# Moving one normalisation root, spreading eight padding writes and re-slotting two sequences in a linear-attention and mixture-of-experts layer on one Trainium2 core

## The chip, the cores and the metric

The kernel runs on one core of a Trainium2 chip. A core has five engines that each run their own instruction list in order and meet only at semaphores: TensorE (PE in the views; PEld is its weight load), VectorE (DVE), ScalarE (ACT), GpSimd (POOL) and SyncE (SP), which here only starts transfers. The metric is the device time of one execution in microseconds. A difference of about 0.2% (0.6 us) is what a measurement of this kernel can tell from no change.

## The reference

The input is 8 sequences of 512 tokens with 128 features. Each sequence goes through a linear attention with 16 heads, is added to its input and normalised; then every token is sent to the best 2 of 8 expert networks, and the result is added and normalised again.

```python
q, k, v = split(x @ w_qkv)                      # 16 heads of 8
q_proj, k_proj = elu1(q @ proj), elu1(k @ proj) # 32 features a head
attn = q_proj @ (k_proj^T v) / (q_proj . sum(k_proj) + 1e-8)
x = layernorm(x + attn @ w_out + b_out)
gate = l2norm(x @ Wp^T) @ l2norm(sim)^T / temperature
top_v, top_i = top_k(gate, 2);  p = softmax(top_v)
h = gelu(x @ W1[e] + b1[e]);    y = h @ W2[e] + b2[e]     # for the two experts e of a token
out = layernorm(x + p0 * y0 + p1 * y1)
```

## The kernel before

**The loop over sequences.** Iteration `s` (1 to 7) works on three sequences at once. For sequence `s` it makes keys, queries and their features (`keys`, `queries`, `exps`, `features`; VectorE's half of a feature is a 128x1024 instruction, L930). For `r = s - 1` it finishes attention and the first normalisation: `row_statistics` on VectorE ends with the variance `ve` (L964), `root_ln1` on GpSimd raises it to the power -1/2 (L374), `norm_rows` on VectorE writes the normalised rows `x2` (L968), and in the next iteration TensorE transposes them (`transpose_x2`, L620). For `q = s - 2` it does the routing: `gate` (L631), `square_norms` on ScalarE, `guard_norms` on VectorE (L973), `root_norm` on GpSimd (L378), then `top_two` on VectorE (L978 scores, up to L997 `member`, which marks the two chosen experts of each token), `rank` on TensorE (how many earlier tokens chose the same expert) and `place` on VectorE (the row in the expert's region).

**GpSimd's list.** For `o = s - 3` GpSimd issues eight scatters of 128 rows each (L393) to the experts' regions of `routed_rows` in DRAM: `first_choice` four, `second_choice` four, the latter after a small iota (L408). GpSimd executes in order, so a root stands behind every scatter that is written ahead of it. The order of one iteration is `first_choice(o)`, `root_norm(q)`, `second_choice(o)`, `root_ln1(r)`.

**The tile loop.** After the loop, 71 tiles of 128 routed rows go through the experts. Slot `i` of this loop transposes tile `i` (L716), multiplies tile `i-1` by W1 (`up`, L724) and tile `i-2` by W2 (`down`, L741); ScalarE does the gelu (L876); VectorE copies the transposed tile and the expert's W1 (`take_tile`, `take_w1`, L1219) and adds b2 (`take_y`, L1228); GpSimd scatters the 128 results (`scatter_y`, L416). Sequences 6 and 7 are not yet routed when this loop begins; the tables `PE_TAIL`, `ACT_TAIL` and `DVE_TAIL` say in which slot each engine does which of their leftover steps. Names end in the sequence: `top6` is `top_two(6)`, `rows7` is `norm_rows(7)`.

**Two lists of tiles.** Tiles 0 to 24 are cut from the first four sequences alone (`first_list`). Tiles 25 to 70 can be cut only when all eight are counted: `list_a` to `list_d` on VectorE. `list_a` also makes `pad_row` (L1064): after the last real row of each expert, 128 zero rows are written to DRAM, eight writes that SyncE issues (`write_pads`, L306 reads the row number, L307 starts the transfer). SyncE also loads the tiles (`load_tile`, L300 and L301), in order, one instruction list for both. A tile load waits for the scatter of the result that held its buffer, 16 tiles earlier; tile 25 also waits for the pads and all row scatters.

Of the kernel before, what the change touches and what calls it, by code (L numbers as in the profile page):

```python
# [15 lines left out]
def build_layer(nc, x, w_qkv, proj_matrix, w_out, b_out, wp, sim, temperature, w1, b1, w2, b2, out, comb_dram):  # L16
# [3 lines left out]
    P = 128  # L20
# [35 lines left out]
    def last_tile(s):  # L56
# [16 lines left out]
    with ExitStack() as ctx:  # L73
# [80 lines left out]
        member = sb("member", [P, T + 1, E], BF16)  # L154
# [127 lines left out]
        def _(sp):  # L282
# [20 lines left out]
            def write_pads():  # L303
                sp.wait_ge(s_pad_row, 1)
                for e in range(E):
                    row = sp.value_load(pad_row[0:1, e:e + 1], min_val=0, max_val=E * CAP - P)  # L306
                    sp.dma_start(xs_dram[bass.ds(row, P), :], pad_rows[:, :]).then_inc(s_pads, 16)  # L307
# [43 lines left out]
            for i in range(NT + 14):  # L351
                if i == PADS_AT:
                    write_pads()
# [17 lines left out]
        def _(pool):  # L371
# [80 lines left out]
            nc.gpsimd.memset(member[:, T, :], 0.0).then_inc(s_dest, 1)  # L452
# [53 lines left out]
        def _(pe):  # L506
# [128 lines left out]
            def rank(s):  # L635
                pe.wait_ge(s_member, s + 1)
# [108 lines left out]
            for i in range(NT + 2):  # L745
# [3 lines left out]
                if at == "gate6_den7":  # L749
# [3 lines left out]
                if at == "num7":  # L753
                    numerators(SEQS - 1)
                    expand(SEQS - 1)
# [20 lines left out]
        def _(act):  # L776
# [93 lines left out]
            load_table(ACT.Gelu)  # L870
# [17 lines left out]
            for i in range(NT + 14):  # L888
                at = ACT_TAIL.get(i)
                if at == "sums7":  # L890
                    take_sums(SEQS - 1)
                if at == "gate6_num7":
                    take_x2(SEQS - 2)
                    square_norms(SEQS - 2)
                    take_numerators(SEQS - 1)
# [19 lines left out]
        def _(dve):  # L915
# [59 lines left out]
            def top_two(s):  # L975
# [13 lines left out]
                for t in range(T):  # L989
# [7 lines left out]
                nc.vector.tensor_tensor(member[:, 0:T, :], chosen[:, :, 0, :], chosen[:, :, 1, :], ALU.add)\  # L997
                    .then_inc(s_member, 1)

# [280 lines left out]
            for i in range(NT + 14):  # L1280
                at = DVE_TAIL.get(i)
                if at == "invert7":
                    invert(SEQS - 1)
                if at == "guard6":
                    guard_norms(SEQS - 2)
                if at == "attn7_top6":
                    normalize_heads(SEQS - 1)
# [98 lines left out]
```

## Time and profile before

| | |
|---|---|
| median of 3 runs | 314.5 us (314.47 to 314.88) |
| the profiled execution | 314.68 us, of which 312.8 us is the span from the first to the last instruction |
| TensorE busy, mean granted clock | 279.2 us (89%), 0.959 |
| VectorE, ScalarE, GpSimd busy | 201.7, 192.4, 177.8 us |
| loop over sequences ends, tile loop begins | about 137.7 us (first tile transposed) |
| last tile transposed | 290.26 us |

TensorE's clock has two levels here: a granted clock of 1.0 is 2.4 GHz and 0.5 is 1.2 GHz. Idle time of an engine counts only where something that ends the execution waits for it.

### The profile page before, as it was taken

To read this page: it belongs to the slowest core of one execution; us is meant where nothing else is said; L and a number is where in the kernel's file an instruction comes from. 1 tells how busy PE (TensorE), PEld (TensorE's weight loads), DVE (VectorE), ACT (ScalarE), POOL (GpSimd) and SP (SyncE) were. 2 spreads that over 40 slices of the span, in tenths; PEclk is the share of its full clock that TensorE was granted. 3 is DMA by queue.
4 is the path that set the end of the run, shared out by engine and by line. 5 is a ranking of instruction groups with operands and counts; after the bars stand their busy time and mean duration, and the time that the engine had idled before them with its cause. 6 is when DMAs were issued, how large, how long until landed. Compare 5 with 4: busy or idle time off the path is not lost.

```text
span 312.8 us, 9098 instructions
## 1 busy us (share of the span) xinstructions
PE 279.2 (89%) x2702; PEld 249.7 (80%) x2702; DVE 201.7 (64%) x770; ACT 192.4 (61%) x518; POOL 177.8 (57%) x204
## 2 busy tenths in 40 slices
PE   5999999999989898959999959999999999999700
PEld 3787878777868777747999949999999999999700
DVE  1596659576858797574766654444444588888871
ACT  3488595957757666852466524556666655777842
POOL 2500121775757676766577777777555547666640
PEclk9999999999999999996999997999999999999955
DMA  5990100120201010331111233333312634554140
GB/s 150 337 290 10 35 3 36 35 71 28 71 26 37 26 38 29 87 98 61 37 46 44 80 108 102 95 96 112 89 53 54 208 100 145 165 173 135 60 168 34
DMA packets 23556, 27.93 MB, mean 89 GB/s; under 512 B 4250, under 2 KB 16584, under 8 KB 23510
## 3 DMA queue, kind: packets, MB, share of 16 engines
q1 hardware_dynamic: 19190, 18.82, 20.7%
q0 software_dynamic: 4320, 8.53, 8.1%
q8 instruction: 24, 0.39, 0.5%
q14 instruction: 22, 0.18, 0.2%
HBM read 16.17 MB, written 11.62 MB: 89 GB/s over the span
## 4 chain that ended last, share of the span: by engine, by line
PE 29%; DVE 9%; issue 6%; DVEq 3%; SPq 3%; DMA 2%; POOL 1%; ACT 1%; POOLq 0%; ACTq 0%
PE pair L724 13%; PE bank L741 6%; PE pair L741 5%; DVEq L1213 3%; DVE z L1245 2%; DVE z L1239 2%; DVE w_t L1219 2%; PE pair L716 2%; SPq L306 1%; DVE st L1251 1%; SPq L307 1%; PE bank L631 1%; DVE y_sb L1228 1%; DVE xtT L1207 1%; DMA yb<-expert_rows 1%
## 5 line engine op out<-in xcount | busy, mean ns | idle before, releaser
L876 ACT ACTIVATE h<-pair,w_t 128x128 f32<-128x128 f32 x284 | 81.2, 369 | 55.8 <-PE pair L724 54.2
L416 POOL DMA_INDIRECT expert_rows<-y_sb,xt x71 | 72.1, 1016 | 39.8 <-DVE y_sb L1228 27.6
L393 POOL DMA_INDIRECT routed_rows<-x,slot_of x64 | 71.2, 1112 | 37.9 <-issue 31.4
L724 PE MATMUL pair<-xtT,w_t 128*128 128x128 f32 x568 | 77.5, 280 | 0.9 <-DVE w_t L1219 0.8
L724 PEld LDWEIGHTS pair<-xtT,w_t 128*128 128x128 f32 x568 | 70.6, 195 | 2.1 <-DVE w_t L1219 1.7
L1219 DVE COPY w_t<-w_sb 128x516 f32 x71 | 31.8, 448 | 24.4 <-issue 23.7
L741 PE MATMUL pair<-w_sb,h 128*128 x288 | 38.2, 276 | 0.4 <-ACT h L876 0.4
L741 PE MATMUL bank<-w_sb,h 128*128 x280 | 38.0, 280 | 0.0
L791 ACT ACTIVATE expo<-pair 128x1024 f32<-128x1024 f32 x32 | 33.0, 1030 | 5.0 <-PE pair L510 2.9
L741 PEld LDWEIGHTS pair<-w_sb,h 128*128 128x128 f32 x288 | 35.0, 192 | 0.8 <-issue 0.8
L741 PEld LDWEIGHTS bank<-w_sb,h 128*128 128x128 f32 x280 | 34.9, 196 | 0.1
L792 ACT ACTIVATE relu<-pair 128x1024 f32<-128x1024 f32 x32 | 33.2, 1038 | 0.0
L374 POOL TENSOR_TENSOR rs<-ve,minus_half 128x4 f32<-128x4 f32 x8 | 8.4, 1047 | 28.8 <-DVE ve L964 28.8
L1207 DVE COPY xtT<-pair 128x128 f32<-128x128 f32 x71 | 19.9, 280 | 6.7 <-PE pair L716 6.4
L716 PE MATMUL pair<-ident,xt 128*128 128x128 f32 x71 | 19.8, 279 | 3.4 <-DMA xt<-routed_rows 3.4
L930 DVE SCALAR_TENSOR_TENSOR k_feat<-expo,relu 128x1024 f32<-128x1024 f32 x16 | 19.4, 1213 | 2.1 <-ACT relu L792 2.1
L930 DVE SCALAR_TENSOR_TENSOR q_feat<-expo,relu 128x1024 f32<-128x1024 f32 x16 | 19.5, 1220 | 0.0
L884 ACT ACTIVATE z<-z,nm,rs 128x128 f32<-128x128 f32 x32 | 13.8, 494 | 6.7 <-DVE nm L1265 3.9
L1228 DVE TENSOR_TENSOR y_sb<-pair,w_sb 128x128 f32<-128x128 f32 x36 | 10.3, 285 | 11.4 <-PE pair L741 11.2
L1228 DVE TENSOR_TENSOR y_sb<-bank,w_sb 128x128 f32<-128x128 f32 x35 | 10.0, 287 | 11.3 <-PE bank L741 10.9
L815 ACT ACTIVATE x2T<-bank 128x512 f32<-128x512 f32 x8 | 4.8, 598 | 16.6 <-PE bank L620 16.6
L378 POOL TENSOR_TENSOR inv_norm<-norm_c,minus_half 128x4 f32<-128x4 f32 x8 | 9.8, 1219 | 8.8 <-DVE norm_c L973 8.7
(206 smaller groups left out, 499.9 us busy)
## 6 DMA issues: line engine op xcount, KB each, us to landing
xt<-routed_rows SPq DMA_DIRECT2D x71, 66.0 KB, 1.9
yb<-expert_rows SPq DMA_DIRECT2D x7, 512.0 KB, 3.6
x_tok<-in_L_attn_x_dram SPq DMA_DIRECT2D x8, 256.0 KB, 3.0
w_sb<-in_L_ffn_W_dram SPq DMA_DIRECT2D x1, 2048.0 KB, 9.4
out_dram<-z SPq DMA_DIRECT2D x7, 256.0 KB, 2.1
expert_rows<-y_sb,xt POOLq DMA_INDIRECT x71
routed_rows<-x,slot_of POOLq DMA_INDIRECT x64
routed_rows<-pad_rows SPq DMA_DIRECT2D x8, 66.0 KB
```

What stands on the lines that cost most here:

```text
L393: pool.indirect_dma_start(out=xs_dram, out_offset=bass.IndirectOffsetOnAxis(ap=slot_of[:, s, t, k:k + 1], axis=0), in_=x2[:, s * T + t, :] ...
L416: pool.indirect_dma_start(out=y_dram, out_offset=bass.IndirectOffsetOnAxis(ap=xt_u[:, i % XR, D:D + 1], axis=0), in_=y_sb[:, i % YR, :], i ...
L716: nc.tensor.transpose(B[2][:, 0:P], xt[:, i % XR, 0:D], ident[:, :]).then_inc(s_tT, 1)
L724: mm = nc.tensor.matmul(B[i % 2][:, cols(c)], w1_t[:, i % WR, cols(c)], xtT[:, i % 2, :], start=True, stop=True)
L741: mm = nc.tensor.matmul(B[3 + i % 2][:, 0:D], h[:, i % 2, cols(c)], rows[:, bass.ds(offset, D)], start=(c == 0), stop=(c == CH - 1))
L791: nc.scalar.activation(expo[:, i % 2, :], src, ACT.Exp)
L792: nc.scalar.activation(relu[:, i % 2, :], src, ACT.Relu).then_inc(s_relu, 1)
L876: ins = nc.scalar.activation(h[:, i % 2, cols(c)], B[i % 2][:, cols(c)], ACT.Gelu, bias=w1_t[:, i % WR, F + c:F + c + 1])
L930: nc.vector.scalar_tensor_tensor(out=dst.rearrange("p j n -> p (j n)"), in0=expo[:, i % 2, :], scalar=1.0, in1=relu[:, i % 2, :], op0=ALU. ...
L1207: nc.vector.tensor_copy(xtT[:, i % 2, :], B[2][:, 0:P]).then_inc(s_tT_sb, 1)
L1219: nc.vector.tensor_copy(w1_t[:, i % WR, :], w1_flat[:, bass.ds(shift[i], CW)]).then_inc(s_w1_t, 1)
L1228: nc.vector.tensor_tensor(y_sb[:, i % YR, :], B[3 + i % 2][:, 0:D], flat[:, bass.ds(shift[i], D)], ALU.add)\
```

## The change

Four things are changed.

- **GpSimd's list in the loop.** `second_choice(o)` is cut in two; `root_ln1(r)` stands between its second and third scatter instead of after its fourth.
- **SyncE's list.** The eight padding writes no longer stand together ahead of slot 13's tile load; one stands ahead of each of eight tile loads, from slot 12 on (ahead of the loads of tiles 16 to 23).
- **Ranks.** VectorE forms the sums over a sequence's four token blocks with two more instructions behind L997, on `member`, which is widened from 5 to 11 blocks. TensorE then needs two products for a rank instead of five.
- **The last two sequences.** The three tables are written anew. ScalarE does `take_x2(6)` and `square_norms(6)` in slot 0 and loads its gelu table behind them instead of ahead of the tail; VectorE does `top6` and `stats7` in slot 3; `rows7` to `place6` move one slot later, `list_a` moves from slot 13 to 14. Result scatters on GpSimd are dealt anew between the row scatters: result 0 now stands ahead of `root_ln1(7)`.

```diff
-    PE_TAIL = {0: "sums7", 1: "gate6_den7", 2: "num7", 3: "mix7", 5: "rank6", 6: "x2T7", 8: "gate7", 11: "rank7"}
-    ACT_TAIL = {0: "sums7", 1: "gate6_num7", 4: "tanh6", 6: "x2T7", 8: "squares7", 12: "tanh7"}
-    DVE_TAIL = {1: "invert7", 2: "guard6", 3: "attn7_top6", 4: "stats7", 5: "rows7", 6: "place6", 8: "weigh6", 9: "guard7",
-                10: "top7", 12: "place7", 13: "list_a", 14: "weigh7", 15: "list_b", 16: "list_c", 18: "list_d"}
-    PADS_AT = 13
-    Y_EARLY = 10
+    PE_TAIL = {0: "sums7", 1: "gate6_num7", 2: "expand7", 3: "mix7", 4: "rank6", 7: "x2T7", 9: "gate7", 12: "rank7"}
+    ACT_TAIL = {0: "sums7_gate6", 1: "num7", 6: "tanh6", 8: "x2T7", 9: "squares7", 13: "tanh7"}
+    DVE_TAIL = {1: "guard6_invert7", 2: "attn7", 3: "top6_stats7", 6: "rows7", 7: "place6", 9: "weigh6", 10: "guard7",
+                11: "top7", 12: "place7", 14: "list_a", 15: "weigh7", 16: "list_b", 17: "list_c", 18: "list_d"}
+    PADS_AT = 12
+    Y_EARLY = 8
...
             for i in range(NT + 14):
-                if i == PADS_AT:
-                    write_pads()
+                if 0 <= i - PADS_AT < E:
+                    write_pad(i - PADS_AT)
                 if i + LOOK < NT:
                     load_tile(i + LOOK)
...
                 if o >= 0:
-                    second_choice(o, range(T))
+                    second_choice(o, range(0, 2))
                 if r >= 0:
                     root_ln1(r)
+                if o >= 0:
+                    second_choice(o, range(2, T))
             first_choice(SEQS - 3, range(T))
             root_norm(SEQS - 2)
             second_choice(SEQS - 3, range(T))
+            scatter_y(0)
             root_ln1(SEQS - 1)
-            for i in range(3):
+            for i in range(1, 4):
                 scatter_y(i)
             first_choice(SEQS - 2, range(T))
             root_norm(SEQS - 1)
+            scatter_y(4)
             second_choice(SEQS - 2, range(T))
-            scatter_y(3)
+            scatter_y(5)
             first_choice(SEQS - 1, range(T))
-            for i in range(4, 10):
+            for i in range(6, 8):
                 scatter_y(i)
             second_choice(SEQS - 1, range(T))
...
             def rank(s):
-                nc.tensor.matmul(rank_bank(s)[:, 0:W], tri[:, :], member[:, :, :].rearrange("p t e -> p (t e)"),
+                nc.tensor.matmul(rank_bank(s)[:, 0:W], tri[:, :], member[:, 1:T + 2, :].rearrange("p t e -> p (t e)"),
                                  start=True, stop=False)
-                for t in range(T):
-                    mm = nc.tensor.matmul(rank_bank(s)[:, (t + 1) * E:W], ones_b[:, :],
-                                          member[:, t:t + 1, :].broadcast_to([P, T - t, E]),
-                                          start=False, stop=(t == T - 1))
-                mm.then_inc(s_rank, 1)
+                nc.tensor.matmul(rank_bank(s)[:, 0:W], ones_b[:, :],
+                                 member[:, T + 2:2 * T + 3, :].rearrange("p t e -> p (t e)"),
+                                 start=False, stop=True).then_inc(s_rank, 1)
...
-                nc.vector.tensor_tensor(member[:, 0:T, :], chosen[:, :, 0, :], chosen[:, :, 1, :], ALU.add)\
+                nc.vector.tensor_tensor(member[:, 1:T + 1, :], chosen[:, :, 0, :], chosen[:, :, 1, :], ALU.add)\
                     .then_inc(s_member, 1)
+                nc.vector.tensor_tensor(member[:, T + 3:2 * T + 3, :], member[:, 0:T, :], member[:, 1:T + 1, :], ALU.add)\
+                    .then_inc(s_member, 1)
+                nc.vector.tensor_tensor(member[:, T + 5:2 * T + 3, :], member[:, T + 3:T + 5, :],
+                                        member[:, T + 5:2 * T + 3, :], ALU.add).then_inc(s_member, 1)
```

GpSimd's list at one iteration of the loop: the iota and the scatters of the second choice, `rs1` is the result of `root_ln1`. Rows with - stood there before, rows with + stand there now.

```order
 L408 IOTA x2 128x4
-L393 DMA routed_rows<-x2,slot_of 33792x132 x4
+L393 DMA routed_rows<-x2,slot_of 33792x132 x2
 L374 TENSOR_TENSOR rs1<-ve1,minus_half 128x4
-L393 DMA routed_rows<-x2,slot_of 33792x132 x4
+L393 DMA routed_rows<-x2,slot_of 33792x132 x6
```

Two of the four scatters have moved behind the root, where they run on into the next iteration's first choice.

SyncE's list before, at the place of the padding writes: the load of tile 16, then the first two of eight padding writes in a row.

```order
L300 TENSOR_LOAD tab
L300 ISA x2
L301 ISA
L301 DMA xt<-routed_rows 128x132
L306 TENSOR_LOAD pad_row
L306 ISA x2
L307 ISA
L307 DMA routed_rows<-pad_rows 128x132
L306 TENSOR_LOAD pad_row
L306 ISA x2
L307 ISA
L307 DMA routed_rows<-pad_rows 128x132
```

The same place now: padding write 0, the load of tile 16, padding write 1.

```order
L306 TENSOR_LOAD pad_row
L306 ISA x2
L307 ISA
L307 DMA routed_rows<-pad_rows 128x132
L300 TENSOR_LOAD tab
L300 ISA x2
L301 ISA
L301 DMA xt<-routed_rows 128x132
L306 TENSOR_LOAD pad_row
L306 ISA x2
L307 ISA
L307 DMA routed_rows<-pad_rows 128x132
```

The load of tile 16 now stands behind the first padding write, and padding writes and loads alternate up to tile 23.

VectorE's list in slot 3 of the changed kernel (its lines are 2 to 10 higher than before from here on): choosing for sequence 6, with the two new `member` rows, then the statistics of sequence 7.

```order
L980 TENSOR_TENSOR scores<-bank,inv_norm 128x16 x2
L987 MAX best<-scores 128x8 x4
L990 TENSOR_TENSOR gap<-best 128x4
L992 MAX_INDEX best_i<-best,scores 128x8 x4
L995 TENSOR_TENSOR chosen<-iota,best_i 128x64
L1001 TENSOR_TENSOR member<-chosen 128x32
L1004 TENSOR_TENSOR member<-member 128x32
L1007 TENSOR_TENSOR member<-member 128x16
L959 BN_STATS st<-bank 128x6 x4
L963 BN_AGGR mv<-st 128x2 x4
L966 TENSOR_SCALAR ve<-mv 128x4
```

Before, the statistics of sequence 7 stood one slot later, behind the copies of tile 3.

## Rows read from the trace of the kernel before

**Rows 1.** The head of the page.

```profile
span 312.8 us, 9098 instructions
```

**Rows 2.** Waits: engine line <- releaser: us in total, times, longest us.

```profile
DVE x L968 <- POOL rs L374: 8.1, 5, 1.6
...
PE bank L620 <- DVE x L968: 6.3, 5, 1.8
...
PE pair L716 <- DMA xt<-routed_rows: 3.4, 1, 3.4
```

**Rows 3.** Timeline, GpSimd, around iteration 7: start us, us, instruction [idle before <-releaser].

```profile
118.03 0.97 POOL L393 DMA_INDIRECT routed_rows<-x,slot_of  x1 [0.30 <-issue]
119.30 1.78 POOL L393 DMA_INDIRECT routed_rows<-x,slot_of  x1 [0.30 <-issue]
121.10 1.05 POOL L374 TENSOR_TENSOR rs<-ve,minus_half 128x4 f32<-128x4 f32 x1
124.62 1.19 POOL L393 DMA_INDIRECT routed_rows<-x,slot_of  x1 [2.47 <-issue]
```

**Rows 4.** Timeline, VectorE, the same stretch.

```profile
115.56 0.19 DVE L997 TENSOR_TENSOR member<-chosen 128x32 bf16<-128x32 f32 x1
115.67 1.22 DVE L930 SCALAR_TENSOR_TENSOR k_feat<-expo,relu 128x1024 f32<-128x1024 f32 x1
...
118.14 0.17 DVE L964 TENSOR_SCALAR ve<-mv 128x4 f32<-128x4 f32 x1
...
119.03 1.22 DVE L930 SCALAR_TENSOR_TENSOR q_feat<-expo,relu 128x1024 f32<-128x1024 f32 x1
120.16 0.42 DVE L937 TENSOR_TENSOR kv_m<-bank,mask 128x256 f32<-128x256 f32 x1
122.18 0.69 DVE L968 TENSOR_TENSOR x<-bank,rs 128x512 f32<-128x512 f32 x1 [1.61 <-POOL rs L374]
```

**Rows 5.** Timeline, TensorE, the same stretch.

```profile
117.12 1.08 PE L556 MATMUL bank<-k_feat,v_tok 128*32 128x128 f32 x32
...
122.93 0.66 PE L620 MATMUL bank<-ident,x 128*128 128x128 f32 x4 [1.14 <-DVE x L968]
```

**Rows 6.** Timeline, VectorE, iteration 7's end.

```profile
131.37 0.26 DVE L978 TENSOR_TENSOR scores<-bank,inv_norm 128x16 f32<-128x16 f32 x2 [0.32 <-POOL inv_norm L378]
...
135.82 1.23 DVE L930 SCALAR_TENSOR_TENSOR q_feat<-expo,relu 128x1024 f32<-128x1024 f32 x1
```

**Rows 7.** Timeline, TensorE, the tile loop's first slots.

```profile
139.74 0.74 PE L620 MATMUL bank<-ident,x 128*128 128x128 f32 x4 [1.76 <-DVE x L968]
...
157.27 0.31 PE L716 MATMUL pair<-ident,xt 128*128 128x128 f32 x1
...
187.16 0.33 PE L716 MATMUL pair<-ident,xt 128*128 128x128 f32 x1 [3.38 <-DMA xt<-routed_rows]
```

**Rows 8.** Busy us by stretch: PE, PEld, DVE, ACT, POOL, granted clock, DMA.

```profile
138.00:150.00 12.00, 9.57 (x77) 7.56 (x78) 5.38 (x17) 3.65 (x17) 7.05 (x8) 0.72 0.23 62
```

**Rows 9.** Timeline, GpSimd, the root of sequence 6's norms.

```profile
147.20 1.04 POOL L378 TENSOR_TENSOR inv_norm<-norm_c,minus_half 128x4 f32<-128x4 f32 x1 [0.75 <-DVE norm_c L973]
```

**Rows 10.** Timeline, VectorE, scores of sequence 6 and variance of sequence 7.

```profile
151.13 0.25 DVE L978 TENSOR_TENSOR scores<-bank,inv_norm 128x16 f32<-128x16 f32 x2
...
156.08 0.17 DVE L964 TENSOR_SCALAR ve<-mv 128x4 f32<-128x4 f32 x1
```

**Rows 11.** The chain that ended last, around the padding writes: start us, us, what.

```profile
175.39 0.12 DVE pad_row L1064
...
176.67 0.40 SPq L306
...
184.53 0.27 SPq L300
...
185.24 1.87 DMA xt<-routed_rows
```

**Rows 12.** Timeline, TensorE: tile 25.

```profile
204.01 0.27 PE L716 MATMUL pair<-ident,xt 128*128 128x128 f32 x1
```

More of the change, by code:

```diff
@@ L153, in build_layer @@
         chosen = sb("chosen", [P, T, 2, E])
-        member = sb("member", [P, T + 1, E], BF16)
+        member = sb("member", [P, 2 * T + 3, E], BF16)
         pos0 = sb("pos0", [P, SEQS + 1, E])
@@ L301, in load_tile, with write_pad @@
                 sp.dma_start(xt[:, i % XR, :], xs_dram[bass.ds(row, P), :]).then_inc(s_xt[i % XR], 16)
[L303 to L307, printed above, removed]
+            def write_pad(e):
+                if e == 0:
+                    sp.wait_ge(s_pad_row, 1)
+                row = sp.value_load(pad_row[0:1, e:e + 1], min_val=0, max_val=E * CAP - P)
+                sp.dma_start(xs_dram[bass.ds(row, P), :], pad_rows[:, :]).then_inc(s_pads, 16)
             def load_y(s):
@@ L451, in _ @@
             nc.gpsimd.memset(tri[:, :], 1.0).then_inc(s_dest, 1)
-            nc.gpsimd.memset(member[:, T, :], 0.0).then_inc(s_dest, 1)
+            nc.gpsimd.memset(member[:, :, :], 0.0).then_inc(s_dest, 1)
             nc.gpsimd.iota(part_i[:, :], [[1, 1]], base=0, channel_multiplier=1).then_inc(s_dest, 1)
@@ L635, in rank @@
             def rank(s):
-                pe.wait_ge(s_member, s + 1)
+                pe.wait_ge(s_member, 3 * s + 3)
                 pe.wait_ge(s_dest, 14)
                 W = (T + 1) * E
-                nc.tensor.matmul(rank_bank(s)[:, 0:W], tri[:, :], member[:, :, :].rearrange("p t e -> p (t e)"),
+                nc.tensor.matmul(rank_bank(s)[:, 0:W], tri[:, :], member[:, 1:T + 2, :].rearrange("p t e -> p (t e)"),
                                  start=True, stop=False)
-                for t in range(T):
-                    mm = nc.tensor.matmul(rank_bank(s)[:, (t + 1) * E:W], ones_b[:, :],
-                                          member[:, t:t + 1, :].broadcast_to([P, T - t, E]),
-                                          start=False, stop=(t == T - 1))
-                mm.then_inc(s_rank, 1)
+                nc.tensor.matmul(rank_bank(s)[:, 0:W], ones_b[:, :],
+                                 member[:, T + 2:2 * T + 3, :].rearrange("p t e -> p (t e)"),
+                                 start=False, stop=True).then_inc(s_rank, 1)
             def keep_warm(n, bank):
@@ L748, in _ @@
                     transpose_sums(SEQS - 1)
-                if at == "gate6_den7":
+                if at == "gate6_num7":
                     transpose_x2(SEQS - 2)
@@ L752, in _ @@
                     denominators(SEQS - 1)
-                if at == "num7":
                     numerators(SEQS - 1)
+                if at == "expand7":
                     expand(SEQS - 1)
@@ L869, in _ @@
                 exps(s, 3)
-            load_table(ACT.Gelu)
             def gelu(i):
@@ L889, in _ @@
                 at = ACT_TAIL.get(i)
-                if at == "sums7":
+                if at == "sums7_gate6":
                     take_sums(SEQS - 1)
-                if at == "gate6_num7":
                     take_x2(SEQS - 2)
                     square_norms(SEQS - 2)
+                    load_table(ACT.Gelu)
+                if at == "num7":
                     take_numerators(SEQS - 1)
@@ L996, in top_two @@
                 dve.wait_ge(s_route, 2 * s + 2)
-                nc.vector.tensor_tensor(member[:, 0:T, :], chosen[:, :, 0, :], chosen[:, :, 1, :], ALU.add)\
+                if s == 0:
+                    dve.wait_ge(s_dest, 4)
+                nc.vector.tensor_tensor(member[:, 1:T + 1, :], chosen[:, :, 0, :], chosen[:, :, 1, :], ALU.add)\
                     .then_inc(s_member, 1)
+                dve.wait_ge(s_member, 3 * s + 1)
+                nc.vector.tensor_tensor(member[:, T + 3:2 * T + 3, :], member[:, 0:T, :], member[:, 1:T + 1, :], ALU.add)\
+                    .then_inc(s_member, 1)
+                dve.wait_ge(s_member, 3 * s + 2)
+                nc.vector.tensor_tensor(member[:, T + 5:2 * T + 3, :], member[:, T + 3:T + 5, :],
+                                        member[:, T + 5:2 * T + 3, :], ALU.add).then_inc(s_member, 1)
             def weigh(s):
@@ L1281, in _ @@
                 at = DVE_TAIL.get(i)
-                if at == "invert7":
+                if at == "guard6_invert7":
+                    guard_norms(SEQS - 2)
                     invert(SEQS - 1)
-                if at == "guard6":
-                    guard_norms(SEQS - 2)
-                if at == "attn7_top6":
+                if at == "attn7":
                     normalize_heads(SEQS - 1)
+                if at == "top6_stats7":
                     top_two(SEQS - 2)
-                if at == "stats7":
                     row_statistics(SEQS - 1)
```

## The prediction

> **What bounds the kernel now.** The waits come first: they say where the busiest engine stands still. TensorE has two waits of size [rows 2]. Five times it waits for VectorE's normalised rows before it can transpose them (6.3 us), and each time VectorE itself was waiting for GpSimd's root (8.1 us). Once it waits 3.4 us for a tile. The timelines show why. In iteration 7 the variance was ready at 118.31, but GpSimd's next scatter had begun at 118.03 and another stood behind it, so the root ran from 121.10 to 122.15 [rows 3, 4]. VectorE had finished its previous instruction at 120.58 and idled 1.61 us; TensorE idled 1.14 us [rows 4, 5]. The fifth wait, at the start of the tile loop, is 1.76 us [rows 7], and something follows it: from 138 to 150 us the mean granted clock is 0.72 [rows 8]. At levels 1.0 and 0.5 that is (1 - 0.72) / 0.5 x 12 = 6.7 us at the lower level, which costs half of it, 3.4 us. The wait for a tile is in the chain that ended last: the row numbers of the padding are ready at 175.51, eight writes fill SyncE's list until 184.53, and only then comes the load of tile 17, which lands at 187.11 [rows 11]. From tile 25 (204.01, rows are named [rows 12]) to the end TensorE waits for practically nothing, so I take that part over unchanged. The question is how much earlier tile 25 is transposed.
>
> **Term 1, the loop.** Two scatters less ahead of the root: the second of four ended at 118.03 - 0.30 = 117.73, so GpSimd is free before the variance. But here a second row matters. The scatter that began at 119.30, inside VectorE's 1.22 us feature instruction (119.03 to 120.25), took 1.78 us where its neighbour took 0.97 [rows 3, 4]: it ended 0.83 us after that instruction did. So GpSimd stands while VectorE runs such an instruction. The Trainium skill ("SBUF — State Buffer", section "Who interferes with whom") says the same of any VectorE instruction with two SBUF inputs against a GpSimd instruction that reads SBUF, and that whoever starts first keeps the port; by that rule the moved root, which used to run in a gap, now competes with x_low and the feature instruction behind it. If the root gets in behind x_low, it is done about 0.9 us after x_low, near 120.0 on the scale of iteration 7, and the rows can start right behind the mask product of 120.16 (ends 120.58). If it is held through the feature instruction too, it ends near 120.25 + 0.9 = 121.15, still 1.0 us earlier than 122.15. I take the first for the loop: x_low begins before the root asks, the feature instruction after. Then TensorE does not wait: the wait and the drain around it are worth 1.3 us (the transposes follow 0.22 us behind the previous ones where nothing waits).
>
> Against it stand the two new VectorE instructions. They depend on each other; a small instruction of this kind takes 0.19 us [rows 4], so I price the pair at 0.42 us (bounds 0.2 and 0.6). They stand ahead of the second feature instruction, which ends at 116.89, and TensorE's sums start at 117.12, only 0.23 us later [rows 4, 5]: nearly all of it reaches TensorE. The three rank products saved are worth about 0.1 us. The scores also wait 0.32 us for GpSimd's other root [rows 6]; GpSimd's first choice starts only 0.4 us earlier relative to TensorE, and its fourth scatter still begins inside a feature instruction, so I leave that wait. Per iteration 1.3 - 0.41 = 0.89 us. Iterations 4 to 7 have the wait: 4 x 0.89 = 3.5 us (the extra 0.07 us of iteration 2, where nothing is gained, is within rounding). Bounds: 2.0 (root held through both) and 4.5 (the 0.32 us wait goes too). **-3.5 us.**
>
> **Term 2, the start of the tile loop.** The times now are on the scale of the old trace, as if iteration 7 had ended as before. In iteration 7 there is no x_low, so the feature instruction of 135.82 to 137.05 [rows 6] follows the variance directly and holds the root; 0.42 us later it ends at 137.47, the root at 138.4, the rows at 139.1: TensorE transposes at 139.1 instead of 139.74 [rows 7]. If the clock then stays up, 3.4 us are saved as well. But VectorE's slot 3 now sets the pace. Choosing for sequence 6 needs the root of its norms, which stood at 147.20 to 148.24 [rows 9]. GpSimd reaches it no sooner: the two scatters that moved behind the other root come first, and the second of them starts just as a feature instruction does; I get 147.05 to 148.1. From the scores to the variance of sequence 7 VectorE needed 156.25 - 151.13 = 5.1 us, a slot's copies included [rows 10]; the new slot 3 holds the same work plus 0.42, less some 0.4 of waits in it. So tile 3's weight copy ends near 153.2, `up` and `down` of 0.9 us each follow, and tile 5 is transposed at 155.05 instead of 157.27 [rows 7]: 2.2 us earlier. The gelu table load on ScalarE moves behind the squares; it is hidden by TensorE's numerators and would cost its 1.5 us (estimate) if those were earlier.
>
> **Term 3, list and pads.** From tile 5 to the ready row numbers it took 175.51 - 157.27 = 18.2 us; `list_a` stands one slot later, 1.9 us, and choosing for sequence 7 is 0.4 longer but a wait of that size ahead of tile 5 is gone: 155.05 + 18.2 + 1.9 = 175.2, I take 175.0. Now SyncE: padding write 0 takes 176.67 - 175.53 = 1.14 us, the load of tile 16 starts 0.71 us after its first instruction (184.53 to 185.24) and lands 1.9 us later [rows 11]: 178.75, about when TensorE wants it. After that each slot holds a write and a load. The eight writes came every (184.53 - 176.67) / 7 = 1.12 us; a load has the same steps, so a pair takes 2.25 us, more than the 1.9 us of a slot: SyncE paces tiles 17 to 23. Tile 23 lands at 175.0 + 1.16 + 0.71 + 7 x 2.25 + 1.9 = 194.5, tile 25 is transposed two slots later at 198.3, against 204.01. **-5.7 us** for terms 2 and 3 together (bounds: -8 if slot 3 isn't late and a pair takes 2.1 us; -3 if the clock falls for as long as before).
>
> **The sum.** 314.68 - 3.5 - 5.7 = 305.5 us against the profiled execution (its span is 312.8 us [rows 1], the rest lies around it and is taken over), which is 0.2 us above the median; I give 305.4 us.
>
> **The rivals.**
> 1. *The clock falls all the same.* Between the sums (end 136.9) and the gate product (140.6 in my count) TensorE still does only transposes and waits, 3.7 us against 4.7 before. In the loop, 1.14 us of waiting never brought the clock down. Against a dip: the stretch is shorter. For it: it is closer to the old one than to the loop's. With the old 6.7 us, 3.4 us are lost, of which slot 3's wait hides 1.4: 307.4 us; half as long, 306.4.
> 2. *GpSimd is held less.* The fourth scatter of the first choice and the one in the tail start within 0.1 us of a feature instruction. If they get in ahead, the 0.32 us wait goes in four iterations and slot 3 starts 1.1 us sooner: 305.4 - 0.9 - 1.1 = 303.4 us.
> 3. *The loop's gain is given back.* The root is held through both instructions, the fourth scatter then starts inside the next feature instruction and is held too, and the first choice and the root of the norms come 1.5 us late; the scores wait for that. Each iteration is then 0.7 us longer than before instead of 0.9 shorter: 305.4 + 3.5 + 4 x 0.7 = 311.7 us, and up to 313 with a later tail.
> 4. *Slower than before: GpSimd becomes the bound of the tile loop.* Tile 24 needs result 8's scatter, and 36 GpSimd transfers stand between the loop's end and that. At 0.97 + 0.30 = 1.27 us each they have some 1.5 us to spare. If VectorE's copies hold each by 0.35 us more (the held ones above lost 0.3 to 0.8), 12.6 us come on top, tile 25 goes from 198.3 to 209, and the time is 305.4 + 11 = 316.4. It decides from about 0.3 us a transfer; in the old tile loop nearly all took 0.97, which speaks against it.
>
> **How the numbers follow.** Forecast 0.45, rival 1 0.28, rival 2 0.15, rival 3 0.09, rival 4 0.03. The range 303.0 to 308.2 takes in the forecast, rivals 1 and 2 and the bounds of the new instructions; it leaves out rivals 3 and 4 and a little more. Every case but rival 4 is faster by over 0.2% (0.6 us, about what a measurement tells apart); a thin part of rival 3 ends level: faster 0.95, same 0.02, slower 0.03.
>
> **What would show it.** Right: no wait of TensorE for the normalised rows in the loop, iterations of 16.4 us instead of 17.3; the root right behind x_low; in the tile loop no wait over 1 us, tile loads every 2.2 to 2.3 us from tile 16 to 23 with TensorE waiting some 0.3 us for each; tile 25 about 9 us earlier. Wrong in its steps: scores waiting 1 us or more for the root of the norms (rival 3), a stretch at granted clock 0.5 behind 140 us (rival 1), a tile load waiting for a result scatter (rival 4). The prediction is wrong as a whole if the loop does not shorten, or if the tile pace after 25 changes from 1.9 us.

## The result, and the profile after

The changed kernel takes 305.63 us (median of 4 runs, 304.97 to 306.19) against 314.49 us; the ratio is 0.9719 (95% interval 0.9694 to 0.9744). The forecast was 305.4 us, with a range of 303.0 to 308.2. The profiled execution took 304.97 us, its span is 303.1 us against 312.8 [rows 1]. A second measurement of the same kernel, made later beside other runs, gave 306.7 us against 313.8 us (below). The profiles of the two differ above all in TensorE's clock at the start of the tile loop, which the prediction had put down as a rival.

The head of its page:

```profile
span 303.1 us, 9067 instructions
```

Waits of the changed kernel (engine line <- releaser: us in total, times, longest us), to be held against [rows 2]:

```profile
SPq L306 <- DVE pad_row L1074: 29.8, 1, 29.8
...
PE bank L560 <- DVE k_feat L932: 1.9, 4, 0.5
...
DVE scores L980 <- POOL inv_norm L378: 1.0, 3, 0.3
...
PE bank L624 <- DVE x L970: 0.7, 1, 0.7
...
PE pair L718 <- DMA xt<-routed_rows: 0.5, 1, 0.5
```

The five waits for the normalised rows (6.3 us) are down to one of 0.7, the wait for a tile from 3.4 to 0.5. New is a wait of 0.46 us for the feature instruction in three iterations (3 to 5), behind the two `member` adds that stand ahead of it. The fourth of these waits, at sequence 7's sums, stood there before the change:

```profile
PE bank L556 <- DVE k_feat L930: 0.5, 1, 0.5
```

SyncE's own wait, 29.8 us for the padding's row numbers, comes back in the experiments.

GpSimd's timeline in an iteration of the changed kernel, and from the root at the loop's end to the root of sequence 6's norms:

```profile
97.63 1.73 POOL L393 DMA_INDIRECT routed_rows<-x,slot_of  x1 [0.30 <-issue]
100.03 1.42 POOL L374 TENSOR_TENSOR rs<-ve,minus_half 128x4 f32<-128x4 f32 x1 [0.67 <-DVE ve L966]
101.65 1.03 POOL L393 DMA_INDIRECT routed_rows<-x,slot_of  x1 [0.20 <-issue]
...
132.02 1.95 POOL L374 TENSOR_TENSOR rs<-ve,minus_half 128x4 f32<-128x4 f32 x1 [2.00 <-DVE ve L966]
...
135.51 0.97 POOL L393 DMA_INDIRECT routed_rows<-x,slot_of  x1 [0.30 <-issue]
...
141.59 1.07 POOL L378 TENSOR_TENSOR inv_norm<-norm_c,minus_half 128x4 f32<-128x4 f32 x1
```

VectorE's, the same stretches:

```profile
99.85 0.69 DVE L921 TENSOR_TENSOR xT_lo<-xT,xT_hi 128x512 fp32r<-128x512 f32 x1
100.46 1.22 DVE L932 SCALAR_TENSOR_TENSOR q_feat<-expo,relu 128x1024 f32<-128x1024 f32 x1
101.60 0.41 DVE L939 TENSOR_TENSOR kv_m<-bank,mask 128x256 f32<-128x256 f32 x1
101.93 0.68 DVE L970 TENSOR_TENSOR x<-bank,rs 128x512 f32<-128x512 f32 x1
...
131.84 1.23 DVE L932 SCALAR_TENSOR_TENSOR q_feat<-expo,relu 128x1024 f32<-128x1024 f32 x1
...
134.00 0.69 DVE L970 TENSOR_TENSOR x<-bank,rs 128x512 f32<-128x512 f32 x1 [0.60 <-POOL rs L374]
...
135.49 1.27 DVE L932 SCALAR_TENSOR_TENSOR q_feat<-expo,relu 128x1024 f32<-128x1024 f32 x1
```

In the loop the root begins inside x_low (99.85 to 100.54) and ends 0.91 us behind it, at 101.45; it isn't held by the feature instruction that began at 100.46. The rows follow the mask product without a gap, where VectorE idled 1.6 us before [rows 4]. At the loop's end there is no x_low: the root begins inside the feature instruction (131.84 to 133.07) and ends 0.90 us behind that. The second scatter behind this root begins 0.02 us after a feature instruction (135.49) and still takes 0.97 us, so the root of sequence 6's norms begins 11.0 us behind sequence 7's sums (141.59 - 130.57), where the prediction had 12.5 (147.05 - 134.54).

TensorE's timeline: the sums of iterations 4, 5 and 6, the rows of sequence 6, the gate product of sequence 6, and tiles 5, 16 and 25 (of before in [rows 5, 7, 12]):

```profile
82.19 1.08 PE L560 MATMUL bank<-k_feat,v_tok 128*32 128x128 f32 x32 [0.46 <-DVE k_feat L932]
98.58 1.08 PE L560 MATMUL bank<-k_feat,v_tok 128*32 128x128 f32 x32 [0.46 <-DVE k_feat L932]
114.58 1.08 PE L560 MATMUL bank<-k_feat,v_tok 128*32 128x128 f32 x32
...
134.75 0.66 PE L624 MATMUL bank<-ident,x 128*128 128x128 f32 x4 [0.75 <-DVE x L970]
136.09 1.19 PE L635 MATMUL bank<-gate_w,x2T 128*128 128x136 f32 x8 [0.69 <-ACT x2T L817]
...
150.21 0.27 PE L718 MATMUL pair<-ident,xt 128*128 128x128 f32 x1
...
174.35 0.33 PE L718 MATMUL pair<-ident,xt 128*128 128x128 f32 x1
...
194.37 0.27 PE L718 MATMUL pair<-ident,xt 128*128 128x128 f32 x1
```

The window behind sequence 7's sums (busy us of PE, PEld, DVE, ACT and POOL, granted clock, DMA share, GB/s), against 0.72 in [rows 8]:

```profile
134.00:146.00 12.00, 10.57 (x111) 9.01 (x111) 9.18 (x41) 6.17 (x22) 8.89 (x10) 1.00 0.32 81
```

And SyncE's queue: the first padding write, the load behind it, the second and the last write:

```profile
171.22 0.37 SPq L307 DMA_DIRECT2D routed_rows<-pad_rows  x1
172.37 0.34 SPq L301 DMA_DIRECT2D xt<-routed_rows  x1
173.47 0.35 SPq L307 DMA_DIRECT2D routed_rows<-pad_rows  x1
...
187.44 0.36 SPq L307 DMA_DIRECT2D routed_rows<-pad_rows  x1
```

From such rows the execution is divided into five pieces, which serve for all runs below. The first is from the sums of iteration 1 to those of iteration 7 (before: from 33.26 to 134.54 us), the next four end at the transposes of tiles 5, 16, 25 and 70. The last columns are the mean granted clock of the 12 to 15 us behind sequence 7's sums, and the time of the profiled execution.

| kernel | loop | to tile 5 | to 16 | to 25 | to 70 | clock | us |
|---|---|---|---|---|---|---|---|
| before | 101.28 | 22.73 | 24.17 | 22.57 | 86.25 | 0.72 | 314.68 |
| changed | 97.15 | 19.64 | 24.14 | 20.02 | 86.07 | 1.00 | 304.97 |
| root_alone | 95.74 | 21.71 | 24.10 | 22.59 | 86.28 | 0.76 | 308.64 |
| pads_alone | 101.28 | 22.65 | 24.20 | 18.19 | 86.49 | 0.76 | 309.78 |
| ranks_alone | 102.20 | 22.51 | 24.25 | 22.84 | 85.94 | 0.76 | 315.48 |
| tables_alone | 101.19 | 23.46 | 23.47 | 25.59 | 86.30 | 0.77 | 317.68 |
| five_products | 95.74 | 19.63 | 23.75 | 20.20 | 86.30 | 1.00 | 302.46 |
| feature_later | 96.47 | 19.63 | 24.34 | 19.10 | 85.84 | 1.00 | 303.45 |
| pads_slot18 | 97.53 | 21.24 | 23.87 | 17.88 | 85.86 | 0.88 | 303.91 |
| five_slot18 | 95.70 | 19.64 | 23.81 | 18.05 | 86.57 | 1.00 | 299.99 |
| changed_again | 97.59 | 21.22 | 24.25 | 20.43 | 85.66 | 0.88 | 306.70 |
| tables_back | 97.55 | 20.54 | 24.29 | 18.67 | 85.89 | 0.88 | 304.52 |
| root_back | 102.23 | 23.36 | 24.45 | 19.44 | 85.73 | 0.76 | 312.93 |
| slot18_warm | 97.54 | 19.64 | 23.85 | 17.90 | 85.83 | 1.00 | 302.90 |

Before to changed: 4.1 us in the loop, 3.1 up to tile 5, 2.6 between tiles 16 and 25, the rest within 0.2. The pieces leave out what lies ahead of iteration 1's sums, 32.1 to 33.6 us, which changes from profile to profile, and some 23 us behind tile 70. Are these the pieces of the change that they look like?

### The profile page after: what moved, and what is told of

Its sections match the earlier page's. It is cut to its first block, busy times and chain, and to the rows that moved or that the text cites. A ratio compares the mean times of both kernels' runs of the same rounds, so it can differ in the third digit from the quotient of the medians.

```text
span 303.1 us, 9067 instructions
## 1 busy us (share of the span) xinstructions
PE 275.4 (91%) x2678; PEld 246.3 (81%) x2678; DVE 204.8 (68%) x786; ACT 192.1 (63%) x518; POOL 179.1 (59%) x204
## 4 chain that ended last, share of the span: by engine, by line
PE 54%; DVE 15%; issue 10%; POOL 9%; SPq 5%; DMA 3%; DVEq 1%; POOLq 0%; ACT 0%; ACTq 0%
PE pair L726 17%; PE bank L743 8%; PE pair L743 8%; POOL routed_rows L393 7%; DVE k_feat L932 3%; PE pair L512 2%; PE pair L718 2%; PE pair L513 2%; PE pair L514 2%; PE bank L560 2%; PE bank L526 2%; DVE q_feat L932 2%; POOL inv_norm L378 1%; DVE st L959 1%; PE bank L588 1%
## 5 line engine op out<-in xcount | busy, mean ns | idle before, releaser
L393 POOL DMA_INDIRECT routed_rows<-x,slot_of x64 | 69.2, 1081 | 27.0 <-issue 21.4
L726 PE MATMUL pair<-xtT,w_t 128*128 128x128 f32 x568 | 75.7, 276 | 0.9 <-DVE w_t L1229 0.8
L726 PEld LDWEIGHTS pair<-xtT,w_t 128*128 128x128 f32 x568 | 69.0, 192 | 1.7 <-DVE w_t L1229 1.5
L743 PEld LDWEIGHTS bank<-w_sb,h 128*128 128x128 f32 x280 | 34.0, 192 | 0.3 <-issue 0.2
L374 POOL TENSOR_TENSOR rs<-ve,minus_half 128x4 f32<-128x4 f32 x8 | 11.1, 1390 | 32.8 <-DVE ve L966 32.8
L932 DVE SCALAR_TENSOR_TENSOR q_feat<-expo,relu 128x1024 f32<-128x1024 f32 x16 | 19.6, 1223 | 0.0
L512 PE MATMUL pair<-xT_hi,wq_hi 128*128 128x512 f32 x32 | 14.0, 438 | 0.1
```

Source lines behind the costliest of these rows:

```text
L393: pool.indirect_dma_start(out=xs_dram, out_offset=bass.IndirectOffsetOnAxis(ap=slot_of[:, s, t, k:k + 1], axis=0), in_=x2[:, s * T + t, :] ...
L512: nc.tensor.matmul(dst, w_hi, m_hi, start=start, stop=False)
L726: mm = nc.tensor.matmul(B[i % 2][:, cols(c)], w1_t[:, i % WR, cols(c)], xtT[:, i % 2, :], start=True, stop=True)
L743: mm = nc.tensor.matmul(B[3 + i % 2][:, 0:D], h[:, i % 2, cols(c)], rows[:, bass.ds(offset, D)], start=(c == 0), stop=(c == CH - 1))
L932: nc.vector.scalar_tensor_tensor(out=dst.rearrange("p j n -> p (j n)"), in0=expo[:, i % 2, :], scalar=1.0, in1=relu[:, i % 2, :], op0=ALU. ...
```

## The experiments

**Each part alone, from the kernel before.** The edits are those of the change shown above, one at a time: the root's place in the loop; the padding's eight writes from slot 12 on; the two products with the two adds; the three tables, with the result scatters on GpSimd as they ask for.

root_alone: 

> The kernel before with nothing but the root moved between the second and third scatter inside the loop. Theory (the root waited for two scatters; behind x_low it is in time): no wait of TensorE for the normalised rows in iterations 4 to 7, each 16.0 us instead of 17.3 because the two member adds are missing, 4 x 1.3 = 5.2 us: 309.3 us, with the wait of 1.8 us, the clock at half speed near 140 us and the tile wait of 3.4 us all still there. Rival (the loop's gain is given back, the root is held through the feature instruction too): 313 us or more.

pads_alone: 

> The kernel before with nothing but the padding writes dealt one to a slot from slot 12. Theory (eight writes in a row fill SyncE's list and tile 17 waits for them): the row numbers are ready at 175.5 as before, the loads follow every 2.25 us from 178.7 and just keep ahead of TensorE, so the wait of 3.4 us, the low clock of 188 to 191 and nothing else go: tile 25 at about 198.6 instead of 204.0, 309.2 us. Rival (a pair of write and load every 2.25 us costs as much as the eight in a row, since the load of tile 25 waits for all of them): 313.5 us or more.

ranks_alone: 

> The kernel before with nothing but the ranks in two products and the two member adds. Theory A (the adds delay the second feature instruction and so TensorE's sums, whatever else there is): 0.4 us in each of six iterations and again in the tail: 317.3 us. Theory B (in iterations 4 to 7 the loop's length is set by GpSimd's round of first choice, root of the norms, second choice, root of the variance, through the normalised rows to the next first choice, in which the adds don't stand, so they hide in the wait): 0.4 us twice and once in the tail, 315.3 us.

tables_alone: 

> The kernel before with nothing but the new tables of the tile loop (and GpSimd's scatters dealt as they ask for). Theory (they bring tile 5 forward by some 2 us, but the row numbers of the padding come at about 174.8 instead of 175.5 since the list stands a slot later, and eight writes in a row then hold tile 17 as before): 313.8 us, the wait for tile 17 longer than 3.4 us. Rival (what is gained at tile 5 stays to the end): 311.5 us or less.

| alone | us (before 314.37) | ratio, 95% interval |
|---|---|---|
| root | 305.9 (304.9 to 308.6) | 0.974 (0.9709 to 0.9772) |
| pads | 310.2 | 0.987 (0.9848 to 0.9892) |
| ranks | 314.25 | 1.0007 (0.9987 to 1.0027) |
| tables | 317.0 | 1.0087 (1.0062 to 1.0113) |

The root alone gives 8.5 us, nearly as much as the whole change, and more than its theory had. In the loop it is as expected: iterations of 15.9 to 16.0 us, 95.74 against 101.28. At the start of the tile loop it is also the root that brings sequence 6's rows, so TensorE's wait for them there is 0.75 us and no longer 1.76 [rows 7], and tile 5 comes 1.0 us earlier. That is all the profile shows, and it is of the longest execution. The six executions took 304.9 to 308.6 us, the two longest at a mean clock of 0.957, the others at 0.963 to 0.972; in which stretch the shorter ones kept the higher clock no profile shows. Two stretches of the profile's windows, and the wait for tile 17, which stays:

```profile
136.00:140.00 4.00, 4.00 (x43) 3.27 (x43) 1.20 (x3) 1.14 (x8) 3.09 (x4) 0.50 0.43 107
...
180.00:184.00 4.00, 3.20 (x19) 3.20 (x20) 1.35 (x7) 1.14 (x4) 2.58 (x5) 0.71 0.37 99
```

```profile
180.80 0.33 PE L718 MATMUL pair<-ident,xt 128*128 128x128 f32 x1 [3.40 <-DMA xt<-routed_rows]
```

The pads alone give 4.2 of the 5.3 us that the theory had: no wait for a tile is left, tiles 16 to 25 take 18.2 us instead of 22.6, 17.1 being nine slots of 1.9.

The ranks alone change nothing that can be told, so of the two theories B (315.3 us) is the nearer. The profiled execution, 1.2 us above the median of its 12, shows part of A too: three iterations 0.4 us longer, one 0.3, the last 0.6 shorter. The 12 took 313.4 to 316.7 us; whether the adds are hidden in the shorter ones, and what decides it, is open.

The tables alone are slower by 2.7 us, so both the theory (313.8 us) and its rival (311.5) were wrong. They don't bring tile 5 forward: it comes 0.7 us later (23.46 against 22.73). Then `list_a` stands a slot later, and the wait behind eight writes in a row grows from 3.4 us to 5.7, with a stretch at the lower clock behind it. Tables alone, TensorE and a window:

```profile
189.11 0.48 PE L718 MATMUL pair<-ident,xt 128*128 128x128 f32 x1 [5.66 <-DMA xt<-routed_rows]
```

```profile
188.00:192.00 4.00, 2.89 (x14) 2.90 (x15) 1.35 (x7) 0.67 (x3) 2.92 (x3) 0.50 0.50 117
```

**The changed kernel without one cost, and with one more instruction.**

five_products, the ranks in five products again and no adds: 

> The changed kernel with the ranks in five products again and without the two member adds. Theory (the adds delay the second feature instruction, which TensorE's sums wait for 0.46 us in the iterations): iterations of 16.0 us instead of 16.4, 3 x 0.4 us, 0.4 at sequence 7's sums and 0.4 in slot 3: 303.6 us. Rival (the iterations of 16.4 us are made by GpSimd's round with its held scatters, in which the adds don't stand): 305.2 us, the sums' wait gone but another in its place.

feature_later:

```diff
                 if q >= 0:
                     guard_norms(q)
+                    nc.vector.tensor_copy(idle[:, 4 * s:4 * s + 4], part_f[:, 0:1].broadcast_to([P, 4]))
                 features(s, 0)
```

> The changed kernel with one more small VectorE instruction (a copy of 128x4, about 0.15 us) ahead of each iteration's first feature instruction. In the iterations of 16.4 us GpSimd's fourth scatter of the first choice starts 0.05 us behind that instruction and takes 2.0 us; in those of 16.0 us it starts 0.3 us ahead of it and takes 0.97. Theory (who starts first keeps the other out, and the held scatter makes the root of the norms late, for which the scores wait 0.3 us): more work on VectorE makes the loop shorter, 16.0 us in all iterations, 304.5 us. Rival (the added instruction only adds): 306.2 us or more.

pads_slot18:

```diff
-    PADS_AT = 12
+    PADS_AT = 18
...
-                if 0 <= i - PADS_AT < E:
-                    write_pad(i - PADS_AT)
+                if i == PADS_AT:
+                    write_pads()
```

> The changed kernel with all eight padding writes together again, but at slot 18, behind the loads of tiles 16 to 21. SyncE stands for 29.8 us at the wait for the row numbers of the padding, while those tiles' buffers are free from 149.1 to 169.5 us. Theory (the cost of the padding is that it stands ahead of loads that don't need it, not that it is written in one piece): the writes run from 171 to 180 us, tile 22 lands at about 183 when TensorE wants it at 185.6, and tiles 16 to 25 follow every 1.9 us: 2.9 us less, 302.7 us. Rival (a block of eight holds whatever stands behind it, tile 22 now): 305 us or more.

five_slot18: 

> Both together, five products and the padding at slot 18. If both theories hold and the two are apart, 305.6 - 2.0 - 2.9 = 300.7 us. If the padding's row numbers or GpSimd's result scatters bound the tile loop instead, 302 to 303 us.

Against 313.69 us of before in this set: five_products 302.7 us (0.9651, 0.9628 to 0.9673), feature_later 303.0 (0.9665, 0.9641 to 0.969), pads_slot18 304.3 (0.9697, 0.9673 to 0.9721), five_slot18 301.1 (0.9598, 0.9575 to 0.9621).

Without the adds TensorE's sums wait for the feature instruction only once, at sequence 7:

```profile
PE bank L560 <- DVE k_feat L934: 0.4, 1, 0.4
```

Every iteration takes 15.9 to 16.0 us, and the rival falls: GpSimd's held scatter is still there (2.0 us) and the scores still wait 0.3 us for the root of the norms in four iterations, but nothing comes of it. The adds cost 0.4 us, the held scatter 0.3, on the same way to the same feature instruction; the slack takes one of them and not both. The loop is 1.4 us shorter (95.74 against 97.15), about the 3 x 0.4 us of the theory. Its other 0.8 us do not show: up to tile 5 both take 19.6 us. By the ratios the kernel is 2.1 us faster than the changed one (0.9651 against 0.9719); of the difference between the two profiles 0.9 us lies ahead of iteration 1's sums, where no add runs. So what the adds cost outside the loop stays open. five_slot18, with both edits, is 0.4 us from the sum that was expected.

The one more instruction makes the kernel faster, as the theory had it (303.0 us, 304.5 expected). In the changed kernel the fourth scatter of the first choice, on GpSimd, and the feature instruction, on VectorE, begin 0.05 us apart:

```profile
91.95 2.01 POOL L393 DMA_INDIRECT routed_rows<-x,slot_of  x1 [0.31 <-issue]
...
108.35 0.97 POOL L393 DMA_INDIRECT routed_rows<-x,slot_of  x1 [0.30 <-issue]
```

```profile
91.90 1.22 DVE L932 SCALAR_TENSOR_TENSOR k_feat<-expo,relu 128x1024 f32<-128x1024 f32 x1
...
95.07 0.26 DVE L980 TENSOR_TENSOR scores<-bank,inv_norm 128x16 f32<-128x16 f32 x2 [0.33 <-POOL inv_norm L378]
...
108.69 1.22 DVE L932 SCALAR_TENSOR_TENSOR k_feat<-expo,relu 128x1024 f32<-128x1024 f32 x1
```

At 91.9 the feature instruction is ahead and the scatter takes 2.01 us, the iteration 16.39; an iteration later VectorE has one more task (the first list of tiles), is 0.4 us later, the scatter gets in and takes 0.97, and this iteration and the next take 16.0. With a small copy in every iteration, feature_later:

```profile
75.64 0.97 POOL L394 DMA_INDIRECT routed_rows<-x,slot_of  x1 [0.30 <-issue]
```

```profile
75.66 1.24 DVE L933 SCALAR_TENSOR_TENSOR k_feat<-expo,relu 128x1024 f32<-128x1024 f32 x1
```

Now it is 0.97 us in all iterations but the first, and the loop takes 96.47 instead of 97.15. That is 0.7 of the 1.1 us expected; the rest of what the run gained lies between tiles 16 and 25, where I can't say what the copy has to do with it.

Padding behind the loads of tiles 16 to 21: SyncE's queue in pads_slot18.

```profile
140.07 35.26 SPq L301 DMA_DIRECT2D xt<-routed_rows  x7
176.10 8.22 SPq L307 DMA_DIRECT2D routed_rows<-pad_rows  x8
185.56 18.90 SPq L301 DMA_DIRECT2D xt<-routed_rows  x14
```

The eight writes run in one piece, later than I had counted (from 176, as the load of tile 21 must wait for result 5's scatter), and still TensorE waits for no tile load: 17.9 us from tile 16 to 25 instead of 20.0. But the time is 304.3 us and not 302.7: up to tile 5 it takes 21.24 us instead of 19.64, at a granted clock of 0.88. Is that the edit, or the execution?

**On one chip: the changed kernel again, two parts undone, and the clock.** Undone are the tables (with the scatters they ask for) and the root's place. slot18_warm is pads_slot18 with idle transposes of the identity:

```diff
                 if at == "sums7":
+                    keep_warm(6, B[4])
                     transpose_sums(SEQS - 1)
                 if at == "gate6_num7":
+                    keep_warm(6, B[3])
                     transpose_x2(SEQS - 2)
+                    keep_warm(5, B[3])
                     gate(SEQS - 2)
```

changed_again: 

> The changed kernel as it is, beside the three others of this set on the same chip: 305.6 us, between 305.0 and 306.2 as far as the clock falls or holds behind sequence 7's sums.

tables_back: 

> The changed kernel with the tables of before and the result scatters dealt as before; root, padding and ranks stay changed. Theory A, that of the prediction (the new tables bring tile 5 forward by 2 us, which stays to the end less the later list): 307 us or more. Theory B (alone they brought tile 5 0.6 us later, and the list a slot later; what looked like their gain is the earlier root and the clock that no longer falls): the row numbers of the padding come a slot earlier against the tiles, the loads stay ahead of TensorE, and the time is 304 us, or 306.5 at most if the clock falls in most executions.

root_back: 

> The changed kernel with the root behind all four scatters again in the loop; everything else stays changed. Theory (the root is most of the gain, in the loop and through the rows of sequence 6 at the start of the tile loop, where the wait of 1.8 us and the low clock come back): iterations of 17.3 to 17.7 us, 5.5 us in the loop and 2 us behind it, 312.5 us. Rival (only the term of the loop, 3.5 to 4 us): 309.5 us.

slot18_warm: 

> The changed kernel with the padding together at slot 18 and 17 idle transposes of TensorE (the identity into banks that are free) in its three waits between sequence 7's sums and the gate product of sequence 6. Padding at slot 18 gave 304.3 us where 302.7 was expected, with a granted clock of 0.88 between 133 and 147 us of its profile. Theory (the clock falls in some executions because TensorE waits three times there, and that is the whole shortfall): granted clock 1.0 there in the profile, 302.5 us, executions closer together. Rival (the shortfall is in the tiles behind, or the added transposes delay what they stand ahead of): 304 us or more.

| | us (before 313.81) | ratio, 95% interval |
|---|---|---|
| changed_again | 306.7 (306.0 to 307.2) | 0.9767 (0.9745 to 0.9789) |
| tables_back | 304.6 | 0.9697 (0.9677 to 0.9718) |
| root_back | 312.0 (309.8 to 313.9) | 0.9939 (0.9914 to 0.9964) |
| slot18_warm | 302.9 (302.2 to 303.4) | 0.9647 (0.9625 to 0.9669) |

Without the new tables the kernel is 2.1 us faster. At the same granted clock of 0.88 tile 5 comes 0.7 us earlier (20.54 against 21.22), and since the list is made a slot earlier, the loads have more of a lead and tiles 16 to 25 take 18.7 us instead of 20.4. Theory B holds; the prediction's price for the later list (1.9 us) is about right, the expectation that the tables bring tile 5 forward was not. Without the root's move 5.3 us are lost (312.0 us, 312.5 expected): in the profile 4.6 in the loop and 2.1 up to tile 5, where the clock is 0.76 and no longer 0.88, with 1.0 won back between tiles 16 and 25.

The clock: the same kernel, profiled twice, shows 1.00 and 0.88 behind sequence 7's sums, with the same three waits of 0.94, 0.75 and 0.69 us. changed_again, the gate product and the window, then the window of slot18_warm:

```profile
135.82 2.18 PE L635 MATMUL bank<-gate_w,x2T 128*128 128x136 f32 x8 [0.69 <-ACT x2T L817]
```

```profile
133.00:147.00 14.00, 12.38 (x111) 10.40 (x112) 9.08 (x41) 6.35 (x22) 10.54 (x12) 0.88 0.28 75
```

```profile
133.00:147.00 14.00, 13.63 (x139) 11.60 (x136) 10.55 (x46) 6.33 (x24) 10.61 (x11) 1.00 0.30 75
```

The gate product takes 2.18 us where it took 1.19. At 0.88 the lower level holds (1 - 0.88) / 0.5 x 14 = 3.4 us and costs half, 1.7; tile 5 is 1.6 us later. With 17 idle transposes in the three waits the clock stays at 1.00, tile 5 comes after 19.64 us again, and the time is 302.9 us, 0.4 from what was expected. From tile 5 on its pieces and those of pads_slot18 agree within 0.03 us, so the shortfall of pads_slot18 was the clock and not the padding. One expectation failed: the executions don't lie closer together (302.2 to 303.4 us, against 303.4 to 304.6). And the changed kernel held its clock once without idle transposes, so that they are what held it here rests on one profile and on five times that all lie below those of pads_slot18.

## Why the prediction came out right, and where it was off

**The whole.** 305.4 us forecast, 305.6 measured, and by the pieces nearly so: tile 25 was to come 9.2 us earlier and came 9.6. The mechanism of the root and of the padding was right. That the sum is so near is in part luck: terms 2 and 3 are each 0.9 us off, in opposite directions, and in the second measurement, with the lower clock, the same kernel takes 1.1 us more. And the parts are not worth what the terms seem to say, because they share the same waits: alone they give 8.5, 4.2, 0 and -2.7 us, in sum 10.0.

**Term 1, the loop: right, 0.6 us too small.** -3.5 forecast, -4.1 in the first profile and -3.7 in changed_again. The root gets in behind x_low and not behind the feature instruction, as chosen; the adds reach the sums (0.46 us, 0.41 priced). The two sides had errors that partly cancel: iteration 3, which I had at no loss, takes 0.4 us more than before, and in the last two the scatter gets in ahead (rival 2, its first half), worth 0.4 each. In changed_again it does so in one iteration fewer.

**Term 2, the start of the tile loop: 0.9 us too small.** Tile 5 was to come 2.2 us earlier than the loop's gain explains; it came 3.1, and 1.5 where the clock fell. The rows of sequence 6 came 1.0 us earlier at their transposes (0.6 forecast), and root_alone shows the same. Two steps went otherwise. The prediction delayed the last feature instruction by the 0.42 us of the adds once more, although they delay sequence 7's sums just as much: from those sums to that instruction it is 1.27 us (131.84 - 130.57), 1.28 before. And GpSimd was to reach the root of sequence 6's norms no sooner, but the scatter that was to be held got in (135.51). Both together, that root began 1.5 us sooner than forecast, in both profiles of the changed kernel. That VectorE's slot 3 then sets the pace was right, and it does so because the new tables put `top6` and `stats7` together there: they cost 0.7 us.

**Term 3, list and pads: 0.9 us too large.** From tile 5 to tile 25 it took 46.7 us before; 43.25 were forecast (198.3 - 155.05), and it took 44.2. So tile 25 stands 63.8 us behind sequence 7's sums, just as forecast (198.3 - 134.5), because the two errors cancel. The row numbers of the padding were ready 39.9 us behind those sums (170.48 - 130.57), which is 0.5 us sooner than forecast (175.0 - 134.5) and not 0.9. The pace of a pair, 2.25 us by count, is 2.23 us for five pairs and 2.5 for the last two, which takes the 0.5 back. The small waits were not as foretold, some 0.3 us for each load from tile 16 to 23. The first profile has one, 0.45 us for tile 23; the second has four, for tiles 16, 18, 20 and 22, the longest 0.96 us:

```profile
PE pair L718 <- DMA xt<-routed_rows: 1.7, 4, 1.0
```

**Rival 1, the clock.** I gave it 0.28, and half a dip 306.4 us. The first profile has no dip, the second has half of one (3.4 us at the lower level for 6.7), at 306.7 us. Its price was worked out wrongly all the same: slot 3's wait was to hide 1.4 us of the loss, and it hid next to nothing, 1.6 of 1.7 us being there at tile 5. In the second profile `scores` started at 143.72, behind VectorE's copies for tile 2, which TensorE's slower products had made late; the root of the norms had ended at 142.39. Whether it changes from one execution to the next or from one measurement to the next isn't shown: the four executions of the first measurement took 305.0 to 306.2 us, the five of the second 306.0 to 307.2, and one of each was profiled.

**Rival 2, GpSimd held less.** It came true in part: in two of the four iterations, and for the scatter at the loop's end. Its price of 2.0 us for all of it is about what these were worth, 0.8 in the loop and 0.9 at tile 5, but the 0.9 did not last to tile 25. **Rivals 3 and 4** are out: no iteration of the changed kernel is longer than 16.4 us, and the pace behind tile 25 is that of before (86.07 us against 86.25). Rival 4 counts 36 transfers where the list has 35, which changes nothing.

**What would have been better.** five_slot18 at 301.1 us is the fastest that was run, 0.9598 of before. It still has the new tables, and no idle transposes; neither the tables of before nor idle transposes were tried together with it.

## What to carry to other kernels

An instruction that is queued behind work which isn't late itself was the largest gain here, and its gain has an echo wherever its output is waited for again, here at the start of the next loop. A block of transfers did better behind the loads that don't need it, in one piece, than dealt out ahead of them: what counts is what stands behind it in the queue. Dealt out behind them it was not run. Undo each part of a change that wins as a whole: here one of four cost 2 us, and another (the adds) 1.4 us in the loop and about 2 in all beside the others, though alone it cost nothing that can be told.

## What of the hardware was not expected

Two engines whose instructions begin within 0.05 us of each other make two lengths of the same loop, 16.0 and 16.4 us, and an instruction more on one of them can shorten it. The Trainium skill ("SBUF — State Buffer", section "Who interferes with whom") says that the order of issue decides who blocks. The pair at 75.64 and 75.66 us agrees in that the scatter, first by 0.02 us, wasn't held (0.97 us); but VectorE's instruction wasn't blocked either, it was only 0.02 us longer for being second, where a scatter that was second by 0.05 us took 2.01 us. At such distances the recorded starts don't settle it: twice in the changed kernel (124.30 feature, 124.34 scatter; 135.49 and 135.51) the scatter took 0.97 us with the feature recorded ahead.

TensorE's clock fell or held in the same kernel with the same three waits, 2.4 us in all. The Trainium skill ("TensorE: Matmul & The Clock Gate", Part 1) calls the slow stretch at a kernel's start run-variable. Here the stretch lies in the middle of the kernel; the two profiles, 1.00 and 0.88, differ as well, but they come from two measurements, so they don't show that it goes by the single run.
